# Self-attention with single-precision row groups in a three-stage transformer kernel, and a new order of its work

### Which function is being tuned?

```python
# layer 0
mask = (j <= i) & (i - j < 64)
bias = slopes[:, None, None] * (j - i)
sa = _mha(x, x, swq, sbq, swk, sbk, swv, sbv, swo, sbo, mask, bias)       # A
x = _layernorm(x + sa, g1, be1)
ca = _mha(x, mem, cwq, cbq, cwk, cbk, cwv, cbv, cwo, cbo, None, None)     # B
x = _layernorm(x + ca, g2, be2)
ff = gelu(x @ w1 + b1) @ w2 + b2
x = _layernorm(x + ff, g3, be3)
# layer 1: rmsnorm on queries and context, attention C, residual, rmsnorm
out = softmax(mask(Q K^T * scale)) V @ Wo
return rmsnorm(x + out, g_out)
```

### What does the change do?

In A the bfloat16 parts, the selections and KS and QS are gone: two float32 projections (KQ) write keys and queries into four groups of 32 partitions, two heads in each, the bias comes in through a rank-2 product, the mask is added by bfloat16 products, and the maxima are transposed into spare rows (M) without GpSimd. The projection of B's keys stands after A's second X, no longer after all of A's maxima. B's and C's key parts are stored once and read back by partition rows of 8 KB with a broadcast. QS in B and C uses two halves of 64 rows. P, R and D go by halves of the heads. The residual enters the output projections as a product with the identity into PSUM; the value bias is added in the copy W; the norms read PSUM directly. The last attention's query is projected from x[3] and scaled afterwards by the broadcast rms (Y). ORDER is new, with more idle matmuls, and the value accumulator's bank joins the others (8 instead of 7).

```diff
-XTA@1 KA@3+2 QA@6 VA@2 KSA.1@4 KSA.0@2 QSA1.0@0 QSA0.1@3 QSA0.0@6 CN KSA.2@4 KSA.3@1 XA0.0@02 XA0.1@34 QSA1.1@0
-xA1.0@12 xA1.1@56 mA0.0@0 CTB@1 MA0.1@4 MA1.0@3 SA0.0@56 MA1.1@4 KB@0 SA0.1@12 PA0.0 PA0.1 SA1.0@56 PA0.2 PA0.3
-RA0 SA1.1@12 DA0@0 BO@4 PA1.0 PA1.1 WA0@0 CTC@6+1 OA0@2 PA1.2 NA0 PA1.3 RA1 VC@4+1 DA1@2+1 XTB0@5 QB0@0+1 WA1@4
...
+LW XTA0@0+12 XTA1@1+1 KQA@01 vA@2 CN CTB@0 XA0.0@31 XA0.1@20 KB@4 XA1.1@31 MA0@0 xA1.0@45 SA0.1@12 SA0.0@67 MA1@1
+PA0.2@2 PA0.3 rA0.1 PA0.0@6 PA0.1 SA1.0@12 rA0.0 DA0.0@6 DA0.1@7 SA1.1@45 wA0@7 OA0@1+1 NA0 PA1.0@4 PA1.1 RA1.0
+PA1.2@5 PA1.3 RA1.1 DA1.0@1 DA1.1@5 XTB0@4 cTC@7 QB0@4 WA1@5 OA1@1+1 NA1 QSB0@54 KC@7 xB0.2@56 xB0.0@12+3 xB0.1@34
+XTB1@0 QB1@0+3 xB0.3@12 VB@5 QSB1@30+2 xB0.4@45 xB0.6@67+1 mB0.0@1+1 xB0.5@23+1 mB0.1@0+1 SB0.1@45+1 xB0.7@01
+SB0.3@67+1 SB0.0@45+1 xB1.1@23 SB0.2@67 MB0.2@0 xB1.4@45+1 mB0.3@1 xB1.0@23 SB0.5@67 PB0.0@0 SB0.6@45 xB1.5@67 PB0.1
...
             def stack_k(s):
 
-                n, at, i = KEYS[s], 0, STAGE[s]
+                n = KEYS[s]
                 for part, count in enumerate(PAIRS):
-                    sp.wait_ge(k_steps[s], (1, 3, 4)[part])
-                    sp.dma_start(kd[s][:, at:at + count, :], ks[:, part:part + 1, 0:n].to_broadcast([P, count, n])
-                                 ).then_inc(k_stored[s], 16)
-                    at += count
-                sp.wait_ge(k_stored[s], 16 * len(PAIRS))
-                for half in range(2):
+                    sp.wait_ge(*part_made(s, part))
+                    sp.dma_start(kd[s][part].rearrange("x s k -> s x k"), ks[:, part, 0:n]
+                                 ).then_inc(k_stored[s][part], 16)
+                for part, count in enumerate(PAIRS):
+                    sp.wait_ge(k_stored[s][part], 16)
+                    first = ROW_X + DH * BLOCKS[part]
                     for g in range(2):
-                        first = LOCAL // 2 * half
-                        sp.dma_start(kst[i][rows_in(g, ROW_X, HALF), first:first + LOCAL // 2, :],
-                                     kd[s].rearrange("(h d) g k -> (d g) h k", d=DH)
-                                     [:, LOCAL * g + first:LOCAL * g + first + LOCAL // 2, :]
-                                     ).then_inc(k_stacked[s], 16)
+                        one = kd[s][part].rearrange("(g o d) s k -> g o d (s k)", g=2, d=DH)[g]
+                        sp.dma_start(kst[s][rows_in(g, first, first + DH * count), :, :].rearrange("p s k -> p (s k)"),
+                                     one.to_broadcast([count, DH, LOCAL * n])).then_inc(k_stacked[s], 16)
 
...
+            def window_mask(t, bank, g, by_query):
+
+                for first, last, band_of in (((0, 4, band),) if t else ((0, 2, first_band), (2, 4, band))):
+                    fixed, moved = (twice, band_of) if by_query else (band_of, twice)
+                    nc.tensor.matmul(bank[:, first * P:last * P].rearrange("p (v k) -> p v k", k=P),
+                                     fixed[half_rows(g), :],
+                                     moved[half_rows(g), :].rearrange("p (o k) -> p o k", o=1
+                                                                      ).to_broadcast([BLK, last - first, P]),
+                                     start=(first == 0), stop=False, skip_group_check=True)
...
+                    for v in range(4):
+                        half, i = v // 2, v % 2
+                        key = (2 * t + half) * BLK
+                        for g in range(2):
+                            rows_of = group_rows(g, n)
+                            mm = nc.tensor.matmul(both[g][:, v * P:(v + 1) * P], q_own[rows_of, i, t, half, :, :],
+                                                  k_own[rows_of, i, key:key + 2 * BLK],
+                                                  start=False, stop=(v == 3), skip_group_check=True)
+                            if v == 3:
+                                mm.then_inc(dve_filled, 1)
+                    return
...
+                elif name == "Y":
+                    pe.wait_ge(power_done[t], POWER_AT["PRE"])
+                    mm = nc.tensor.matmul(dst[:, 0:P], rms[:, t:t + 1].to_broadcast([P, P]), ident[:, :], start=True,
+                                          stop=True)
...
+                elif name == "M" and s == "A":
+
+                    pe.wait_ge(dve_emptied, max(DVE_AT["X", "A", t, i, 1] for i in range(2)) + 1)
+                    pe.wait_ge(ident_loaded, 16)
+                    for j in range(4):
+                        mm = nc.tensor.transpose(dst[:, j * P:(j + 1) * P], m_own[t][:, j, :], ident[:, :])
...
+                    if s != "C":
+                        pe.wait_ge(res_ready[t], POWER_AT[s])
+                        nc.tensor.matmul(dst[:, 0:D], ident[:, :], res[STAGE[s]][:, t, :], start=True, stop=False)
+                    wait_emptied(pe, ("W", s, t, 0))
...
+                    pe.wait_ge(res_ready[t], POWER_AT["F"])
+                    nc.tensor.matmul(dst[:, 0:D], ident[:, :], res[2][:, t, :], start=True, stop=False)
                     for f in range(FF // P):
-                        mm = nc.tensor.matmul(dst[:, 0:D], hT[t][:, f, :], w2[:, f, :], start=(f == 0),
+                        if f % 2 == 0:
+                            pe.wait_ge(act_emptied, ACT_AT["U", s, t, f // 2] + 1)
+                        mm = nc.tensor.matmul(dst[:, 0:D], hT[t][:, f, :], w2[:, f, :], start=False,
                                               stop=(f == FF // P - 1))
...
+            def own_projections(step):
+
+                both = [empty_banks(step.key + (n,)) for n in range(2)]
+                pe.wait_ge(slopes_loaded, 16)
+                for n in range(2):
+                    nc.tensor.matmul(both[n][:, 0:LQ], slopes[:, n * P:(n + 1) * P], slopes[:, 2 * P:], start=True,
+                                     stop=False)
+                for _ in range(step.warm):
+                    for n in range(2):
+                        nc.tensor.matmul(both[n][:, LQ:2 * LQ].rearrange("p (a b) -> p a b", b=P), idle[:, :],
+                                         idle[:, :].rearrange("p (o b) -> p o b", o=1).to_broadcast([P, 2, P]),
+                                         start=False, stop=False, skip_group_check=True)
+                wait_emptied(pe, *[("XT", "A", t, 0) for t in range(QT)])
+                for n in range(2):
+                    pe.wait_ge(early_loaded[n], 16)
+                    nc.tensor.matmul(both[n][:, 0:LQ], w_own[n][:, 0, :], x_pad[:, PAD:], start=False, stop=True)
+                    mm = nc.tensor.matmul(both[n][:, LQ:2 * LQ], w_own[n][:, 1, :], x_pad[:, PAD:], start=True,
+                                          stop=True)
+                    mm.then_inc(act_filled if by_act(step, step.key + (n,)) else dve_filled, 1)
+
+            def stack_queries(step):
+
+                _, s, t, _ = step.key
+                both = [empty_banks(step.key + (half,)) for half in range(2)]
+                keep_warm(both[0], step.warm)
+                pe.wait_ge(sel_loaded, 16)
+                done, made = (split_steps, 2 * SPLIT_AT["Q", s, t, 0]) if s == "B" else (qf_steps[t], 2)
+                pe.wait_ge(done, made + 1)
+                for part in range(3):
+                    if part == 2:
+                        pe.wait_ge(done, made + 2)
+                    for j in range(4):
+                        for half in range(2):
+                            mm = nc.tensor.matmul(both[half][:, j * P:(j + 1) * P], sel[half_rows(half), j, part, :],
+                                                  qs[half_rows(half), t, part, :], start=(j == 0 and part == 0),
+                                                  stop=(j == 3 and part == 2), skip_group_check=True)
+                            if j == 3 and part == 2:
+                                mm.then_inc(act_filled if by_act(step, step.key + (half,)) else dve_filled, 1)
 
...
+            def own_operands(step):
+                act.wait_ge(act_filled, ACT_AT[step.key + (0,)] + 1)
+                act.wait_ge(early_loaded[0], 16)
+                src = banks_of(step.key + (0,))
+                nc.scalar.copy(k_own[:, 0, PAD:], src[:, 0:LQ])
+                for i in range(2):
+                    ins = nc.scalar.activation(own_queries(0, i), windows(src), ACT.Identity,
+                                               bias=q_own_col[:, i:i + 1], scale=q_mask[:, i:i + 1])
+                ins.then_inc(act_emptied, 1)
+
             for step in STEPS:
...
-            def selections():
-
-                dve.wait_ge(marks_loaded, 16)
-                for slot in range(LOCAL):
-                    nc.vector.tensor_scalar(sel[:, slot, :, :], sel_slot, slot_cols[:, slot:slot + 1], None, ALU.mult
-                                            ).then_inc(sel_set, 1)
-
...
+            def raw_copy(s, t, r):
+                dve.wait_ge(pv_done, PV_AT["P", s, t, 2 * r + 1] + 1)
```

(172 more changed lines are left out.)

643 lines of the change are left out of this document (315 added, 328 removed).

### Where does the old version spend its time?

One profiled execution on the slowest core, in us unless ns is written; L12 is line 12 of the kernel. 1 busy time (PEld: TensorE's weight loads), 2 busy tenths in 40 slices (PEclk: granted clock), 3 DMA queues, 4 the chain that ended last, 5 costly groups with the idle time before them and its releaser, 6 DMA issues.

```text
span 128.1 us, 3719 instructions; the slowest of 8 cores (125.1 to 128.1 us)
## 1 busy us (share of the span) xinstructions
PE 99.8 (78%) x1502; PEld 63.4 (49%) x1502; DVE 81.3 (63%) x199; ACT 70.8 (55%) x117; POOL 43.5 (34%) x133
## 2 busy tenths in 40 slices
PE   0582999788797549798889799877878968889950
PEld 0271395565683416363555458644543835557620
DVE  4099353992295516989899530567969989953052
ACT  4140033268734402398666999635694597699510
POOL 8990024362632302203423166303315233360011
PEclk9998569999999965799999999999999999999999
DMA  3899710001418850000000033640000000000001
GB/s 64 173 265 227 256 43 5 0 0 51 160 47 183 181 132 8 3 0 0 5 0 5 0 123 128 150 101 0 0 0 3 5 0 5 0 0 5 5 0 41
DMA packets 5648, 7.61 MB, mean 59 GB/s; under 512 B 528, under 2 KB 5024, under 8 KB 5568
## 3 DMA queue, kind: packets, MB, share of 16 engines
q1 hardware_dynamic: 5456, 6.72, 19.8%
q0 software_dynamic: 176, 0.66, 2.3%
HBM read 5.66 MB, written 1.70 MB: 57 GB/s over the span
## 4 chain that ended last, share of the span: by engine, by line
PE 29%; DVE 28%; ACT 16%; DMA 12%; issue 5%; POOL 5%; SPq 2%; POOLq 1%; DVEq 0%
DVE negmax L715 19%; ACT probs L635 10%; DMA kst<-k_parts_B 6%; PE pv L454 5%; PE ps L530 4%; PE ps L398 4%; DMA marks<-in_c_marks_dram 4%; PE ps L516 4%; DVE sel L677 3%; DMA k_parts_B<-ks 3%; PE ps L518 2%; PE ps L351 2%; PE ps L542 2%; PE ps L507 2%; POOL rs L895 1%
## 5 line engine op out<-in xcount | busy, mean ns | idle before, releaser
L715 DVE TENSOR_REDUCE negmax<-ps 128x1 f32<-128x512 f32 (+3 forms) x62 | 44.0, 768 | 6.3 <-PE ps L398 6.0
L635 ACT ACTIVATE probs<-ps 128x1024 f32<-128x1024 f32 x36 | 35.1, 1032 | 5.8 <-PE ps L430 4.4
L454 PE MATMUL pv<-probs,vp 128*32 128x128 f32 (+1 forms) x640 | 20.0, 265 | 1.2 <-ACT probs L635 1.0
L398 PE MATMUL ps<-kst,qst 64*128 64x512 bf16 x64 | 12.9, 415 | 6.1 <-DMA kst<-k_parts_B 3.2
L454 PEld LDWEIGHTS pv<-probs,vp 128*32 128x32 f32 x640 | 15.1, 109 | 4.3 <-ACT probs L635 2.1
L632 ACT ACTIVATE qst<-ps,early 128x512 bf16<-128x512 f32 x12 | 8.1, 687 | 15.5 <-PE ps L530 15.4
L895 POOL TENSOR_TENSOR rs<-ms,minushalf 128x1 f32<-128x1 f32 x10 | 5.8, 581 | 29.0 <-DVE ms L769 17.7
L351 PE MATMUL ps<-idle 128*128 128x512 bf16 x36 | 12.6, 403 | 1.6 <-DVE negmax L715 0.8
L430 PE MATMUL ps<-qst,kst 64*128 64x128 bf16 x256 | 11.5, 217 | 1.2 <-ACT qst L642 0.9
L642 ACT CAST qst<-ps 3x256 bf16<-3x256 f32 (+1 forms) x18 | 6.9, 384 | 6.5 <-PE ps L542 6.4
L530 PE MATMUL ps<-qs,sel 128*128 128x128 bf16 x144 | 10.4, 232 | 0.1
(11 more groups left out here) (128 smaller groups left out, 151.7 us busy)
## 6 DMA issues: line engine op xcount, KB each, us to landing
sel_k<-in_c_sel_k_dram SPq DMA_DIRECT2D x1, 768.0 KB, 8.0
kst<-k_parts_B SPq DMA_DIRECT2D x4, 192.0 KB, 3.8
kst<-k_parts_C SPq DMA_DIRECT2D x4, 192.0 KB, 4.1
rows<-in_vectors_dram POOLq DMA_DIRECT2D x1, 640.0 KB, 12.3
cross<-in_cross_dram SPq DMA_DIRECT2D x1, 576.0 KB, 13.6
feed<-in_feed_dram SPq DMA_DIRECT2D x1, 512.0 KB, 8.2
k_parts_B<-ks SPq DMA_DIRECT2D x1, 384.0 KB, 3.6
k_parts_C<-ks SPq DMA_DIRECT2D x1, 384.0 KB, 2.6
```

The costliest lines, as they stand in the source:

```text
L398: nc.tensor.matmul(both[g], q[half_rows(g), n, :], k[half_rows(g), n, :], start=True, stop=True).then_inc(dve_filled, 1)
L454: mm = nc.tensor.matmul(pv[32 * j:32 * j + 32, t, dst:dst + n], vp[i][:, 2 * t + c if s == "A" else c, 4 * quad + j, :], probs[t][:, src:s ...
L635: ins = nc.scalar.activation(probs[t][:, n * 1024:(n + 1) * 1024].rearrange("p (g n) -> p g n", g=2), src, ACT.Exp, scale=SCALE)
L715: return nc.vector.tensor_reduce(dst, src, AX.X, ALU.max, negate=True)
```

### What were the times without the change?

| what | before |
|---|---|
| time, median of 3 runs | 129.12 us (128.61 to 129.38) |
| span of the profiled execution, slowest core | 128.1 us (cores: 125.1 to 128.1) |
| mean granted TensorE clock of that core | 0.945 |
| TensorE matmul busy, instructions | 99.8 us (78%), 1502 |
| VectorE busy | 81.3 us (63%) |
| ScalarE busy | 70.8 us (55%) |
| GpSimd busy | 43.5 us (34%) |
| first maximum of A, of B (start) | 22.68 us, 47.46 us |
| ScalarE exp, all 36 | 35.1 us, 1032 ns each |
| VectorE maxima, all 62 | 44.0 us, 768 ns a piece on average |

### What happened to the run time?

Faster: a run takes 3.3% less time than it did.

The changed kernel takes 125.24 us (median of 3 runs, 124.28 to 126.35) against 129.12 us, a ratio of 0.967 with a 95% interval of 0.957 to 0.977. It is 3.9 us faster, where 18 us were forecast.

A forecast was written before the change was run, and what follows sets the result against it. The prediction held that no engine is full and the time is a chain, whose two longest waits the change cuts. It summed 129.1 - 15.5 - 2.5 to about 111 us, range 105 to 118.

The forecast's parts named there:

- VectorE's wait of 3.33 us for them: Ahead of B: keys there before A is done, wait gone, B's first maximum near 31 to 32, 15 to 16 us earlier.
- the strongest way to a slow end: Float32 row-group products and idle matmuls on a low clock, VectorE waiting in B and C: 131 us; slower has chance 0.03.
- A's start: Start to A's first maximum: only x, two float32 projections and copies needed; maximum near 12, not 22.68, 10 to 11 us gone.
- The rest of A: A after its first maximum: shortens by about 2 us, since its maxima no longer pass through GpSimd.
- Behind B's first maximum: The 80 us of B, feed-forward and C: residual in PSUM, stacking in halves and half-wise P, R, D gain 2 to 3 us.

### Why was the prediction wrong, point by point?

**The main cause.** B's keys came late because their transfer ran on few DMA engines. The forecast said that these keys would be in place before A was done, because they are projected earlier, stored once and read back in 8 KB pieces, and that VectorE's wait of 3.33 us for them would go. This step failed: the wait grew to 10.55 us. In the changed kernel the last transfer landed 14.05 us after its issue, at 43.55 us, 9.5 us after A's queries for B were ready (34.03); in the kernel before it took 7.31 us. The pieces were larger and half as many bytes were stored (as many were read back), but they were spread over too few DMA engines: while all else waited, 2 of 16 engines' worth of time was busy. With only the outermost dimension of the six transfers' sources changed from 3, 2 and 1 copies to 8 rows, same bytes and same pieces (in another order), the landing took 8.24 us and the kernel 118.92 us instead of 125.24. With the old six-copy stacking put back alone, the kernel took 116.60 us. So the read-back, the part that looked like a plain gain, cost 6 to 9 us of the 14 us that the forecast missed. I read the transfer's cost from its bytes and the size of its pieces, and never asked how many engines would carry it.

The Trainium skill, "DMA: Bandwidth & Descriptors", section "Why a DMA increments its semaphore by 16 and not by 1", states a rule for this: a DMA issued from SyncE runs on the largest number of engines up to 16 that divides the slowest dimension (other than 1) of both sides, and on the lowest-numbered ones. By that rule the transfers ran on 3, 2 and 8 engines, the swapped ones on 8, the old ones (48 rows) on 16. The traces agree: the landings took 14.05, 8.24 and 6.81 us in this order; with the loads behind them held back, so that nothing else was in flight, the DMA share was 0.18 at 34 us and 0.12 at 38 to 40 us, 3 and then 2 of 16 engines; and with the dimension changed and the key parts made earlier, the records of the single pieces have 8 of them in flight from 24 to 28 us. Which engines these were no run here shows.

**A second part of the same step.** Projecting the keys early does not make them early. GpSimd splits them, and its queue held 5.5 us of work for the last weights, the key mask, a residual and the context norm ahead of that, itself held up by a weight load that landed at 16.73. The split began at 22.46, though its input was ready at 16.56. With this work moved behind the split, the kernel took 121.75 us, 3.5 us less. The loads of 768 KB behind the transfers were a third part: with them held back, 122.59 us, 2.7 us less. The changed outermost dimension and the moved GpSimd work together gave 114.01 us: all waiting for the keys was gone, and 11.2 of the 14.2 us between forecast and measurement were found. The other 3 us lie in A (below).

**The wait also cost clock.** The forecast named a low clock only as the strongest way to a slow end. In the changed kernel TensorE stood idle from 34 to 43.8 us, the granted clock fell to 0.50, and B began on it: the first pair of products took 0.61 us, against 0.39 with the wait gone. With the outermost dimension changed alone, four of the eight cores had a stretch at 0.50 behind a shorter wait and took 77.9 to 78.1 us from B's first maximum to the end; the other four stayed at 1.00 and took 76.7 to 76.8 us. So such a fall goes with 1.3 us. The changed kernel's cores took 77.8 to 78.9 us; what makes up to 0.9 us more on some of them stays open. The kernel before had paid for this too: its TensorE stood idle for 3.2 us ahead of B, and its clock was 0.50 from 46 to 52 us. The forecast counted the wait, but not the clock behind it.

**A's start: close.** "First maximum near 12" was 12.89, 9.8 us gained where 10 to 11 were forecast. Ahead of the first scores TensorE waited 0.33 us for the context (to 10.74) and transposed it, a step that the forecast left out. The selections, the stacking of keys and their waits are gone from the path as expected.

**The rest of A: mis-sized.** The forecast gave it 2 us. From the first maximum to B's stacked queries it took 21.55 us before (22.68 to 44.23) and 21.14 us after (12.89 to 34.03), 0.4 us. GpSimd's split of the maxima did go, but the float32 products came in. TensorE's timeline of the kernel before and of the changed one, one group of score products each:

```profile
28.03 0.40 PE L423 MATMUL ps<-qst,kst 64*128 64x64 bf16 x16
```

```profile
18.93 1.16 PE L484 MATMUL ps<-q_own,k_own 32*128 32x128 f32 x16
```

There are eight such groups in A, so they take 8 x (1.16 - 0.40) = 6.1 us more of TensorE, and from 12 to 35 us TensorE was busy for 21.6 of 23 us. In the kernel of 114.01 us, in which nothing waits for the keys, the chain of waits lies on TensorE from 11.44 to 28.43 us without a break; rows of it:

```profile
11.44 0.63 PE ps L545 x4
12.07 0.33 PE ps L433 x4
12.40 1.09 PE ps L454 x16
...
26.14 1.09 PE ps L484 x16
...
27.93 0.50 PE ps L597 x2
```

So A is now held by TensorE, where the forecast had priced only the steps that went. That kernel has B's first maximum at 34.4 us and not at 31 to 32, and stands at 114.0 and not at 111; by the rows the float32 products are the largest cause of this rest, but how they and the removed steps share out was not run alone.

**Behind B's first maximum: close.** From there to the end 2 to 3 us were forecast; 1.7 us came (80.6 to 78.9), and 3.9 us (to 76.7) once the clock stayed up. What the single steps gave was not run alone.

### What carries over to other kernels?

Price a transfer by how many DMA engines carry it, not only by its bytes and pieces, and look at its outermost dimension for that: here a broadcast with the copies outermost landed after 14.05 us, with the rows outermost after 8.24, and the old way with its eight times smaller pieces after 6.81. When a producer is moved forward in a program, follow it through each in-order queue to its consumer; a helper engine's unrelated work ahead of it keeps the old date. And when a wait is removed, count the steps that come in on the engine that binds next.

### What did the runs show of the hardware?

During TensorE's wait of 9.8 us the granted clock fell from 1.00 to 0.50, and it was still 0.50 in the first 4 us of B (44 to 48 us); with the wait gone, the stretch in which B begins had 1.00. Short waits can do it as well, and not always: with only the transfers' outermost dimension changed, the clock fell behind a wait of 1.78 us on one core and stayed at 1.00 through waits of 2.17 and 2.11 us on two others. The cores of that kernel whose clock fell took 1.3 us longer from B's first maximum to the end.

With nothing else in flight, transfers with 3 and 2 copies outermost kept 3 and then 2 of 16 DMA engines' time busy (DMA share 0.18 and 0.12); with 8 rows outermost, 8 pieces were in flight at a time. Six copies stored and read back in 1 KB pieces (10.0 us from the last part to the keys) beat one copy stored and read back in 8 KB pieces (18.0 us).

Sixteen float32 products on 32-row groups (128 columns each) took 1.16 us, sixteen bfloat16 products of 64 rows and 64 columns 0.40 us, both at a granted clock of 1.00.
